# A recurrent layer followed by a mixture of experts: layer norm of two slabs moved to ScalarE, mask products moved between the first slabs

### What does this kernel compute?

```python
xh = x @ W_in + b_in
gate_x = sigmoid(block_diag_linear(xh, W_gx, b_gx))
gate_a = sigmoid(block_diag_linear(xh, W_ga, b_ga))
a = exp(complex(-8.0 * gate_a * softplus(a_real), a_imag * gate_a))
xc = sqrt(1.0 - a**2) * complex(xr, xi) * gate_x    # xr, xi: halves of xh
h = linear_scan(a, xc)                              # h[t] = a[t] h[t-1] + xc[t]
out = concatenate([h.real, h.imag]) @ W_out + b_out
...
def expert(muW, gW, ..., w):
    xe = x + w @ muW.T          # the "masks" are products of muW with gate and up weights
    gate = silu(_fused_linear(xe, gW, gqa, gqb, gs, w))
    up = _fused_linear(xe, uW, uqa, uqb, us, w)
    return _fused_linear(gate * up, dW, dqa, dqb, ds, w)
...
x = x + layernorm(recurrence(layernorm(x)))
x = x + layernorm(moe(layernorm(x)))                # x: (2, 2048, 256), float32
```

### What does the change do?

ScalarE normalises slabs 2 and 3 (with the negated mean times the reciprocal deviation, which GpSimd computes, as bias). The statistics of slab 3 get buffers of their own. The four mask products move between the work of the slabs on TensorE, product 0 into a bank of its own; the copies that read them move too. On VectorE the own slab's phases come before its step products, whose second output gets another place; the mask corrections are spread. The filler matmuls (`stay_busy`) change from 26 to 32 at the start and from 6 to 8 before the wait for the scan. The diff, cut to its core:

```diff
@@ -136,7 +136,7 @@
         b2 = [tile(acts, 20), tile(late, 27)]
...
         mask_raw = [tile(late, 20 + i)[:, 0:CHUNK] for i in range(NMASK)]
-        a2 = tile(late, 14)
+        a2 = cs[OWN % 2][:, 1, :]
         root, amp = [tile(extra, 0), tile(late, 19)], [tile(extra, 1), tile(late, 28)]
...
         t1, t2, t3, t4 = tile(late, 12), tile(acts, 20), tile(late, 13), tile(late, 1)
@@ -174,9 +174,10 @@
         after, turns_after, turns_sum, bias_e = (sb(n, [P, SLABS]) for n in ("after", "turns_after", "turns_sum", "bias_e"))
...
         bn1, bn2, bn3, bn4 = (sb(f"bn{i}", [P, 4, 6]) for i in range(1, 5))
-        mv1, mv2, mv3, mv4 = (sb(f"mv{i}", [P, 4, 2]) for i in range(1, 5))
-        powers, var_eps = sb("powers", [P, 2, 4]), sb("var_eps", [P, 4, 4])
-        rs1, rs2, rs3, rs4 = (sb(f"rs{i}", [P, 4]) for i in range(1, 5))
+        mv1, mv2, mv3, mv4, mv5 = (sb(f"mv{i}", [P, 4, 2]) for i in range(1, 6))
+        powers, var_eps = sb("powers", [P, 3, 4]), sb("var_eps", [P, 4, 4])
+        rs1, rs2, rs3, rs4, rs5, nm1, nm5 = (sb(n, [P, 4]) for n in ("rs1", "rs2", "rs3", "rs4", "rs5", "nm1", "nm5"))
+        mv_x, rs_x, nm_x = [mv1] * OWN + [mv5], [rs1] * OWN + [rs5], [None, None, nm1, nm5]
         nm4, inv_low = sb("nm4", [P, 4]), sb("inv_low", [P, 1])
...
         top8 = sb("top8", [P, SUB, 8])
@@ -191,6 +192,8 @@
         xh_ps, xt_ps = (bank_u[:, :], bank_r[:, :]), bank_yy
...
         ga_ps, gx_ps = bank_u, bank_r
+
+        mask_ps = (bank_g[:, :], bank_y[1], bank_y[0], bank_y[1])
...
             return ((bank_g, bank_u), (bank_d, bank_r), bank_y)[s][up]
@@ -232,6 +235,7 @@
             "hid_high", "hid_low", "lrg_high", "lrg_low", "lru_high", "lru_low")
...
             "idle_set", "stack_zero", "rad_ready", "step_wrapped", "step_trig", "own_squared")
+        nm1_ready, = named("nm1_ready")
         w_ext_in, ones_set, w_ext_ready, m_full, m_copied, m_used, state_ready = named(
...
         dve_step, act_step, pool_step = named("dve_step", "act_step", "pool_step")
@@ -462,6 +466,8 @@
...
+                if i == 0:
+                    pe.wait_ge(mask_done, 1)
                 for part, ready in enumerate((mr_ready, mi_ready)):
...
                     wait(pe, m_copied, 2 * i - 1 + part if i else 0)
@@ -484,8 +490,10 @@
...
                     pe.wait_ge(mask_in, 16)
-                pe.wait_ge(xt_ready, SLABS)
-                wait(pe, mask_done, n - 1)
+                else:
+                    pe.wait_ge(xt_ready, SLABS)
+                if n == 3:
+                    pe.wait_ge(mask_done, 2)
                 pp, c = divmod(n, 2)
...
                 for odd in range(2):
@@ -496,7 +504,7 @@
                         weights = mask_raw[j % NMASK]
...
                             at -= c * CHUNK
-                            last = mm(bank_y[n % 2][rows, at:at + width], mask_l[:, k, pp, e, rows], weights[:, at:at + width],
+                            last = mm(mask_ps[n][rows, at:at + width], mask_l[:, k, pp, e, rows], weights[:, at:at + width],
                                       (k, at) == (0, 0), k == KH - 1)
...
@@ -703,7 +711,7 @@
                         last.then_inc(pair_done, 1)
             pe.wait_ge(idle_set, 1)
-            stay_busy(26, bank_a)
+            stay_busy(32, bank_a)
             composite()
...
             pe.wait_ge(ident_in, 16)
@@ -714,23 +722,25 @@
             turn_in(1)
...
             gates(1)
-            for i in range(2, SLABS):
-                turn_in(i)
-                gates(i)
+            mask_mm(0)
+            turn_in(2)
+            gates(2)
+            turn_in(3)
+            mask_mm(1)
+            factor_turn(0)
+            gates(3)
             pe.wait_ge(ones_set, 1)
-            for i in range(2):
-                factor_turn(i)
-                token_sum(i)
-            mask_mm(0)
+            token_sum(0)
+            factor_turn(1)
+            mask_mm(2)
             hidden_rows()
-            mask_mm(1)
-            mask_mm(2)
+            token_sum(1)
+            mask_mm(3)
             factor_turn(2)
             token_sum(2)
-            mask_mm(3)
             pe.wait_ge(later_in, 16 * 5)
             out_bias()
-            stay_busy(6)
+            stay_busy(8)
             pe.wait_ge(g_ready, 1)
...
             out_mm(0)
@@ -811,13 +821,13 @@
...
                 dve.wait_ge(x_loaded[i], 16)
-                norm_stats(bn1, mv1, [x_in[i][:, s, 0:H] for s in range(SUB)], var1)
+                norm_stats(bn1, mv_x[i], [x_in[i][:, s, 0:H] for s in range(SUB)], var1)
...
                     x = x_in[i][:, s, 0:H]
-                    last = ts(xn[:, s, :] if i == OWN else x, x, mv1[:, s, 0:1], rs1[:, s:s + 1], ALU.subtract, ALU.mult)
+                    last = ts(x, x, mv1[:, s, 0:1], rs1[:, s:s + 1], ALU.subtract, ALU.mult)
                 last.then_inc(xn_ready, 1)
             def gate_sums(i):
@@ -880,7 +890,6 @@
                 if i < OWN:
...
                     return
-                dve.wait_ge(m_full, 2 * (OWN - 1))
                 stt(out=a1, in0=h, scalar=1.0, in1=s, op0=ALU.subtract, op1=ALU.mult).then_inc(a1_ready, 1)
...
@@ -945,6 +954,7 @@
...
                 fr, fi = root[OWN % 2], quad[OWN % 2]
+                dve.wait_ge(m_full, 2 * (OWN - 1))
                 dve.wait_ge(trig_ready, SLABS)
...
                 dve.wait_ge(fi_ready, SLABS)
@@ -1196,17 +1206,15 @@
             phases(0)
...
             step_wrap(1)
+            x_stats(2)
             step_parts(0)
             phases(1)
+            step_parts(1)
             squared(0)
-            x_stats(2)
-            step_parts(1)
-            ln1(2)
+            x_stats(3)
             squared(1)
             root_of(0)
-            x_stats(3)
             root_of(1)
-            ln1(3)
             for i in (0, 1):
...
             for i in (0, 1):
@@ -1219,10 +1227,10 @@
             gate_sums(3)
...
             step_parts(2)
+            phases(3)
             step_parts(3)
...
             squared(2)
-            phases(3)
             own_real_part()
...
                 chunk_rest_of(n)
@@ -1249,21 +1257,21 @@
             turned_back(1)
...
             ts(onehot[:], inv_f[:], expert_row[:, 0:1], None, ALU.is_equal).then_inc(onehot_done, 1)
-            for b in range(2):
-                out_stats(b)
+            out_stats(0)
+            mask_low(1)
+            out_stats(1)
             for b in range(2):
...
                 chunk_scale(n)
-            for n in (1, 2):
-                mask_low(n)
             x2_low()
...
             hidden(0, SW[0], 0, shared_bank(0, 1))
-            mask_low(3)
+            for n in (2, 3):
+                mask_low(n)
             soft_start()
...
             soft_end()
@@ -1306,6 +1314,13 @@
                 nc.scalar.preload_act_table_set(name)
+            def ln1(i):
+                act.wait_ge(nm1_ready, i - 1)
+                for s in range(SUB):
+                    x = x_in[i][:, s, 0:H]
+                    last = fn(xn[:, s, :] if i == OWN else x, x, ACT.Identity, scale=rs_x[i][:, s:s + 1], bias=nm_x[i][:, s:s + 1])
+                last.then_inc(xn_ready, 1)
+
             def xt_copy(i):
...
                 wait(act, ga_full, i - 1)
@@ -1432,8 +1447,8 @@
                     act.wait_ge(z_ready, SLABS)
...
                     act.wait_ge(mask_ready, 1)
-                fn(mask_t[n % 3], bank_y[n % 2][:, 0:CHUNK], ACT.Identity, scale=small[:, 7:8])
-                fn(mask_w[:, pp, c * CHUNK:(c + 1) * CHUNK], bank_y[n % 2][:, 0:CHUNK], ACT.Copy).then_inc(mask_done, 1)
+                fn(mask_t[n % 3], mask_ps[n][:, 0:CHUNK], ACT.Identity, scale=small[:, 7:8])
+                fn(mask_w[:, pp, c * CHUNK:(c + 1) * CHUNK], mask_ps[n][:, 0:CHUNK], ACT.Copy).then_inc(mask_done, 1)
             def x2_copy():
@@ -1522,56 +1537,58 @@
             trig(0)
...
             step_angle(1)
+            ln1(2)
             trig(1)
...
             modulus(0)
-            xt_copy(2)
             modulus(1)
...
                 root_logarithm(i)
+            xt_copy(2)
             for i in (0, 1):
                 inverse_root(i)
+            ln1(3)
+            mask_parts(0)
             xt_copy(3)
+            act.wait_ge(later_in, 16 * 5)
+            factor_copy(0)
             set_of("silu_and_others")
...
             input_gate(2)
-            highs_of(SPLIT_AT[0])
-            act.wait_ge(later_in, 16 * 5)
-            act.wait_ge(xt_full, SLABS)
-            factor_copy(0)
             decay_gate(3)
...
             input_gate(3)
-            factor_copy(1)
             trig(2)
+            highs_of(SPLIT_AT[0])
             step_angle(3)
             squares(2)
+            mask_parts(1)
+            trig(3)
             square_sine()
-            own_squares()
-            mask_parts(0)
-            trig(3)
-            squares(3)
             set_of("natural_log_exp_and_others")
             modulus(2)
+            own_squares()
+            squares(3)
+            factor_copy(1)
```

(30 more changed lines are left out.)

### Where does the old version spend its time?

The page is one execution under the profiler, slowest core; times in us unless marked ns, Lnnn a source line. Parts: engine busy times, 40 slices in busy tenths (PEclk is TensorE's granted clock), DMA queues, the critical chain, the costliest instruction groups (busy, mean ns, idle before and its releaser), DMA issues.

```text
span 263.5 us, 3362 instructions; the slowest of 8 cores (257.9 to 263.5 us)
## 1 busy us (share of the span) xinstructions
PE 222.7 (85%) x1198; PEld 153.3 (58%) x1198; DVE 149.4 (57%) x353; ACT 122.7 (47%) x207; POOL 91.0 (35%) x92
## 2 busy tenths in 40 slices
PE   7898018499997399899779999999999999999980
PEld 3543014259867398464445567677668665866780
DVE  1649977999295799938887612631332144214245
ACT  4027866747776621600468684450655074203100
POOL 4110023000000000308655656796386647510412
PEclk9869655979999869689979999999999999999997
DMA  5589300000045800303004207340342030000002
GB/s 141 168 243 304 124 0 0 0 4 0 2 149 148 235 24 0 111 3 104 3 3 147 63 0 224 109 134 0 95 149 64 0 97 0 0 2 0 0 0 80
DMA packets 13746, 19.31 MB, mean 73 GB/s; under 512 B 1697, under 2 KB 12066, under 8 KB 13730
## 3 DMA queue, kind: packets, MB, share of 16 engines
q1 hardware_dynamic: 13442, 18.97, 24.0%
q10 hardware_dynamic: 288, 0.14, 0.2%
HBM read 18.57 MB, written 0.52 MB: 72 GB/s over the span
## 4 chain that ended last, share of the span: by engine, by line
PE 52%; DVE 21%; ACT 10%; POOL 8%; issue 4%; DMA 3%; SPq 0%; DVEq 0%; ACTq 0%
PE bank_g L397 13%; PE bank_yy L397 12%; PE bank_ab L397 8%; PE bank_u L397 8%; PE bank_d L397 7%; POOL hid_lo L1633 3%; DMA early<-in_w_in_t 3%; ACT acts L1302 3%; PE bank_r L397 3%; DVE bn L804 2%; ACT late L1302 1%; ACT L1306 1%; DVE x_lo L1036 1%; POOL rs L1633 1%; POOL dqb_lo L1633 1%
## 5 line engine op out<-in xcount | busy, mean ns | idle before, releaser
L1633 POOL TENSOR_TENSOR hid_lo<-tmp,hid_hi 128x512 fp32r<-128x512 f32 (+1 forms) x15 | 20.7, 1391 | 22.5 <-ACT hid_hi L1302 22.5
L1112 DVE TENSOR_TENSOR tmp<-tmp,bank_r 128x512 f32<-128x512 f32 (+1 forms) x12 | 8.2, 687 | 34.7 <-ACT tmp L1302 26.0
L1633 POOL TENSOR_TENSOR raw<-raw,gu_hi 128x480 f32<-128x480 f32 x16 | 20.6, 1311 | 9.6 <-ACT gu_hi L1302 9.6
L1633 POOL TENSOR_TENSOR sdown_lo<-raw,sdown_hi 128x512 fp32r<-128x512 f32 (+1 forms) x2 | 2.4, 1200 | 61.9 <-ACT sdown_hi L1302 61.9
L1633 POOL TENSOR_TENSOR var_eps<-mv,powers 128x2 f32<-128x2 f32 (+1 forms) x10 | 2.8, 277 | 51.5 <-DVE mv L808 51.5
L1302 ACT ACTIVATE hid_hi<-tmp 128x512 fp32r<-128x512 f32 (+1 forms) x15 | 9.3, 633 | 21.1 <-DVE tmp L1120 21.1
L397 PE MATMUL bank_u<-late,wg 128*128 128x512 f32 x16 | 12.2, 909 | 5.9 <-ACT acts L1302 3.6
L397 PE MATMUL bank_yy<-late 128*64 128x128 f32 (+2 forms) x192 | 14.8, 241 | 1.6 <-DMA late<-in_w_gu 1.6
L397 PEld LDWEIGHTS bank_yy<-late 128*64 128x64 f32 x192 | 13.9, 137 | 3.3 <-issue 2.7
L415 PE MATMUL bank_yy<-ident,early 128*128 128x128 f32 x24 | 4.9, 374 | 12.5 <-DVE early L820 12.5
L1302 ACT ACTIVATE gu_hi<-raw 128x480 fp32r<-128x480 f32 x16 | 8.9, 594 | 12.2 <-DMA raw<-in_w_gu 12.2
(11 more groups left out here) (353 smaller groups left out, 687.5 us busy)
## 6 DMA issues: line engine op xcount, KB each, us to landing
late<-in_w_gu SPq DMA_DIRECT2D x16, 240.0 KB, 3.5
raw<-in_w_gu SPq DMA_DIRECT2D x16, 240.0 KB, 2.8
early<-in_x SPq DMA_DIRECT2D x3, 512.0 KB, 7.0
raw<-in_w_down SPq DMA_DIRECT2D x4, 256.0 KB, 3.3
raw<-in_w_qb SPq DMA_DIRECT2D x4, 224.0 KB, 2.9
raw<-in_s_qb SPq DMA_DIRECT2D x4, 224.0 KB, 3.3
raw<-in_w_sgu SPq DMA_DIRECT2D x4, 176.0 KB, 7.1
raw<-in_w_dqa SPq DMA_DIRECT2D x4, 160.0 KB, 2.4
```

What stands on the lines that cost most here:

```text
L1112: tt(t[0:m, :], t[0:m, :], bank_r[0:m, :], ALU.mult).then_inc(srep_taken, 1)
L1633: return nc.gpsimd.tensor_tensor(out, a, b_, op)
```

### How long did it take before?

| what | value |
|---|---|
| time, median of 3 | 265.87 us (262.36 to 266.47) |
| profiled execution | 265.28 us; span 263.5 us on core 0, the slowest; the others 257.9 to 260.6 us |
| busy: TensorE, VectorE, ScalarE, GpSimd | 222.7, 149.4, 122.7, 91.0 us |
| VectorE busy from 40 to 60 us of the span | 18.67 of 20 us |
| TensorE busy from 80 to 90 us | 6.02 of 10 us, granted clock 1.00 |
| TensorE busy from 90 to 100 us | 8.44 of 10 us, granted clock 0.66 |
| first matmul of the shared expert | 133.64 us |
| TensorE busy from 140 us to the end | 114.50 of 123 us, granted clock 0.99 |

### What happened to the run time?

The edit saved 3.3% of the run time.

The changed kernel takes 255.12 us (median of 4 runs, 254.6 to 255.5), the kernel before 264.55 us (median of 4, 262.36 to 266.47): a ratio of 0.9669 with a 95% interval of [0.9582, 0.9756]. That is 9.4 us less.

The account below looks back on a forecast made before the run. VectorE and the order in which it is fed bound the first half; TensorE's 130 us after it is carried over. 3 + 3.5 - 1 + 3 + 0.9 = 9.4 us off 265.87 gives about 256.5 us, between 251.5 and 261.5.

Parts of the forecast that it names:

- Norms off VectorE: VectorE, nearly full from 40 to 60 us, loses two normalisations and the waits ahead of them, 4.5 us; counted as 3.
- The own slab's gate first and the phases in the gap: VectorE's 5.54 us idle before the own slab's step products: 3.5 us back, less 1 for new waits on TensorE.
- The last mask product out of the way: Between last token sum and output product: nearly 3.9 us comes back, two extra fillers leave 3.
- One mask correction ahead of the low parts: Correction of 1.55 us leaves the place between second norm and low parts; ScalarE's copies there leave about 0.9 us gain.
- The second half: From the shared expert's first matmul at 133.64 us: 130 us of TensorE work, left as it is by the diff.
- The strongest way to slower: TensorE's queue waits for mask weights and copy, its clock falls, delay passes down the factors: 269 us; slower chance 0.03.

### Why the total was right and three of its terms were not

The forecast was 256.5 us, 9.4 us less than before, between 251.5 and 261.5, with a chance of 0.80 for faster by over 2%. The kernel took 255.1 us beside 264.55, a gain of 9.4. The total and the direction were right; that the total fits so well is luck, as it was made up of terms that missed in both directions.

The main cause: in the kernel before, TensorE's last mask product, its copies, the bias product and fillers stood between the last token sum and the output product, and GpSimd worked beside VectorE at the same place. With both moved, the stretch from the first state to the output product fell from 10.7 to 6.6 us, 4.1 of the 7.8 us by which the mean of the cores fell. The work ahead of the first state gave only 1.8 us, because a large gain and a large new loss met there. Three changes of order brought the gains, each put back alone in the changed kernel:

- **The last mask product, its copies and the bias product ahead of the wait for the scan.** Put back, it cost the mean of the cores 2.2 us, and the slowest core, which is the metric, 4.4; put alone into the kernel before, it brought the stretch from 10.7 to 7.9 us and the time to 0.992 of what it was, about 2.1 us less.
- **GpSimd's low parts of a weight moved away from the scans.** Put back, the same stretch grew by 1.8 us. It is the other part of the way from 7.9 to 6.6 us.
- **The own slab's phases ahead of its step products.** VectorE idled 5.54 us there for ScalarE and now 0.35. Put back, on four cores at full clock the stretch from slab 2's gate sum to the first state grew from 38.1 to 41.9 us and their mean span by 4.3 us.

The norms on ScalarE gave 1.5 us, and the shorter way from the output product to the shared expert 1.4. Against these stands a new wait of 8.5 us (mean of the cores), ahead of slab 2's gate sum, which took about 4.3 us back.

Term by term:

- **Norms off VectorE, counted at 3 us.** Half as much. With the norms back on VectorE the kernel took 256.7 us, 1.5 more. The mechanism was named rightly, an engine nearly full, and the size wrongly: the sum took 3 of VectorE's 4.5 us of work and waits as lying on the path (the four figures that it adds up come to 4.84, which changes nothing here). With the new wait behind them taken away, the norms on VectorE cost no more: 1.6 us up to the first state.
- **The own slab's gate first and the phases in the gap, counted at 3.5 less 1 for new waits.** The phases alone were worth 3.8 to 4.3 us, so the gain was right. Its reason was half of the matter: the forecast put VectorE's 5.54 us down to two factor copies ahead of the own slab's gate on ScalarE, but VectorE waited for that slab's sines, which stood behind two more copies, those of slab 1's factors. The waits were the step that failed: they were looked for in TensorE's list, and the costly one is in ScalarE's. The new order puts the copy of slab 0's factors ahead of slab 2's gate; the copy waits 5.84 us for TensorE, and a table load of 1.28 follows. With the gate put ahead of that copy the kernel took 250.5 us, 4.7 less, and its mean 4.3 less. So the term as a whole came out near nothing: all of the work up to the first state gained 1.8 us, of which the norms are 1.5. The statement that the new order takes the gate first held for the own slab only.
- **The last mask product out of the way, counted at 3 us.** More: 4.1 us in the mean and 5.4 between the slowest cores. The forecast read 3.9 us between input and output product on before's slowest core and took 0.9 off for two extra fillers. The 3.9 us came back whole but for 0.14; the extra fillers cost nothing, as all eight were through 2.6 us before the scan released the next ones. The other 1.6 us are VectorE's, 6.43 instead of 8.04 us from the first state to that input, since GpSimd no longer works beside it; the forecast did not speak of that change. In the mean the term is smaller than on the slowest core, because before's stretch varied from 7.9 to 12.3 us: the fillers behind the late product ran at a lowered clock on some cores.
- **One mask correction ahead of the low parts, counted at 0.9.** The stretch from the output product to the shared expert went from 18.7 to 17.2 us, 1.4 less. The correction itself accounts for less than was forecast: the low parts start 0.4 us earlier after the output product. The other 1.0 us is the first low part, 0.69 us instead of 1.69, since it now starts ahead of a subtraction on GpSimd and not behind it. This was read from the two traces; putting the correction back alone was not tried.
- **The second half, carried over.** 130.1 us before, 129.5 after.
- **The strongest way to slower** was a fixed queue on TensorE that waits for mask weights and a mask's copy. TensorE's wait for mask weights ahead of slab 2's matmuls was 0.16 us. A fixed queue did cost 4.3 us, but it was ScalarE's, which waited for a factor turn that stands behind a mask product, and the order gained more.

The mean fell by 7.8 us and the metric by 9.4. The rest is the spread: before's cores lay 5.6 us apart in the profiled execution, after's 2.8. Before's slowest core lay 3.6 us above the mean, 2.2 of it by its later slab 1's gate sum (26.3 against 24.1 us) and 1.2 by the stretch behind the first state (11.9 against 10.7). That stretch no longer varies (6.6 to 6.8 us); the rest of the spread was not followed up.

Set beside the forecast, the two terms up to the first state brought 1.8 us instead of 5.5. What made up for it was 1.1 us more from the mask product, 0.5 more from the way to the shared expert, 0.6 from the second half and 1.6 from the spread, none of which was forecast.

Left open: the filler count at the start (26 instead of 32 gave 255.1 and 256.2 us, no difference beyond the spread), and how the parts ahead of the first state add up. Norms and phases gained 1.5 and 3.8 us there, and the new wait cost 4.6 in the same stretches; that makes 0.7 of the 1.8 us measured. A candidate for the other 1.1 is the place of the copies of slab 1's factors, which now stand behind the own slab's sines on ScalarE; it was not put back alone. Nor was the place of the mask product that the factor turn waits for.

### What carries over to other kernels?

Where a diff moves a task forward in an engine's list, follow what now stands behind it on that engine, and what it itself waits for: here two copies of 0.69 us moved ahead of a gate cost 4.3 us, as they waited for a third engine, which had been given another product first. Work that nobody waits for should not end between the last input and the first output product, and fillers behind it lengthen the loss at a lowered clock; on eight cores the slowest one sets the time, so such a piece costs more than its mean. Look also at which instructions of VectorE and GpSimd fall together: twice here a gain came from that and not from the move itself. Undoing one part at a time shows terms that cancel, which the total hides.

### What did the runs show of the hardware?

- The same 16 filler matmuls took 6.09 us on one core and 3.63 on another in one execution, behind the same instructions. On the second they followed each other at 0.22 us, at a granted clock of 1.00 (2.4 GHz); on the first the leading twelve were 0.39 to 0.43 us apart, at a granted clock of 0.50 (1.2 GHz), and the last four 0.22. Both cores run the same program and had had the same waits (3.20 and 3.21 us ahead of the last factor turn, 1.30 ahead of the bias product); yet from 103 to 108 us the granted clock was 0.61 on the slower core and 1.00 on the other. Which core it hits was not found out.
- VectorE's first two scans of 128x256 took 1.39 us alone and 2.92 while GpSimd had two subtractions of 128x512 and 128x256 (2.34 us) in flight; those took 1.96 beside other work of VectorE. The Trainium skill, "SBUF — State Buffer", section "SBUF: two separate sides", says that the port pair shared by the two is an exclusive lock for a whole instruction, taken by a VectorE operation with two SBUF inputs against a GpSimd operation that reads SBUF. The trace agrees in kind: VectorE lost 1.53 us, about two thirds of what GpSimd's instructions took.
- A table load of ScalarE took 1.28 us and its next activation started 0.01 us behind it (59.24 and 60.53). The Trainium skill, "ScalarE: Activation LUTs", section "What ACT_TABLE_LOAD costs", adds a drain of about 1,380 ns to each switch. At this place the trace shows none: the instruction ahead of the load ended at 59.22, 0.02 us before it. The measurement decides.
- ScalarE took 2.08 us for the normalisation that VectorE did in 1.38, so moving both added 1.4 us of busy time in all and still gained 1.5 us.
